# One semaphore for each tile of chosen rows, and one product of the third last unit moved, at the end of the second expert layer

**Profile.** One profiled execution on the slowest core, in us unless ns is written; L12 is line 12 of the kernel. 1 busy time (PEld: TensorE's weight loads), 2 busy tenths in 40 slices (PEclk: granted clock), 3 DMA queues, 4 the chain that ended last, 5 costly groups with the idle time before them and its releaser, 6 DMA issues.

```text
span 835.9 us, 12448 instructions
## 1 busy us (share of the span) xinstructions
PE 729.3 (87%) x3753; PEld 469.5 (56%) x3756; DVE 406.8 (49%) x928; ACT 290.1 (35%) x725; POOL 153.6 (18%) x153
## 2 busy tenths in 40 slices
PE   4799996999989999979899899998289799798685
PEld 3344442776966444674587788787255465354332
DVE  6687885712776611265526882433862112122137
ACT  3778784404533232502304633312023232121110
POOL 1012122000022043410300000000126444242010
PEclk9899999999997999859999999999589999899898
DMA  8300000000006889771100010003989999989653
GB/s 282 111 0 0 1 0 0 1 1 1 1 1 220 335 281 373 233 220 51 51 2 1 0 51 1 1 1 137 400 327 396 407 407 399 400 316 410 248 183 127
DMA packets 51155, 133.34 MB, mean 160 GB/s; under 512 B 9466, under 2 KB 10378, under 8 KB 51104
## 3 DMA queue, kind: packets, MB, share of 16 engines
q1 hardware_dynamic: 43984, 120.06, 37.9%
q0 software_dynamic: 7120, 12.61, 5.1%
HBM read 120.31 MB, written 20.97 MB: 169 GB/s over the span
## 4 chain that ended last, share of the span: by engine, by line
PE 65%; DMA 17%; DVE 9%; issue 3%; SPq 2%; ACT 2%; POOL 1%; DVEq 1%; POOLq 0%; ACTq 0%
PE PS L968 15%; DMA acc_scratch<-H,ic_pair 5%; PE PS L1000 5%; PE PS L935 5%; PE PS L1058 4%; DMA W<-in_L_ffn_W_dram 4%; PE PS L1060 4%; PE PS L1330 4%; PE PS L1402 3%; PE PS L1070 3%; PE PS L1389 3%; DMA CT<-in_L_ffn_W_dram 2%; PE PS L1211 2%; DMA later<-in_L_ffn_W_dram 2%; PE PS L1089 2%
## 5 line engine op out<-in xcount | busy, mean ns | idle before, releaser
L1678 DVE TENSOR_SCALAR XN<-iota_h,edge_c 128x1024 f16 x156 | 67.4, 493 | 19.5 <-PE PS L1060 16.5
L566 POOL DMA_INDIRECT XN<-tok_scratch,rows_i x31 | 32.0, 1031 | 222.7 <-DVE rows_i L2031 207.5
L935 PE MATMUL PS<-ident,XN 128*128 128x128 f32 x274 | 50.8, 314 | 23.9 <-DVE XN L1575 16.3
L935 PEld LDWEIGHTS PS<-ident,XN 128*128 128x128 f32 x274 | 39.4, 192 | 55.3 <-issue 46.1
L1058 PE MATMUL PS<-XN,B 128*128 x156 | 60.7, 389 | 6.4 <-DVE XN L1678 3.3
L1060 PE MATMUL PS<-XN,B 128*128 x156 | 60.7, 389 | 0.0
L1892 DVE COPY B<-PS 128x512 f32<-128x512 f32 x31 | 21.4, 691 | 74.5 <-PE PS L1389 46.9
L632 ACT ACTIVATE sd<-mv,epsc 128x1 f32<-128x1 f32 x40 | 11.6, 293 | 109.6 <-DVE mv L1560 78.7
L574 POOL DMA_INDIRECT chosen_scratch<-B,rows_i x31 | 31.2, 1008 | 88.9 <-DVE B L1892 77.1
L515 POOL TENSOR_TENSOR X<-X,BC 128x512 f32<-128x512 f32 x16 | 20.4, 1294 | 134.7 <-DVE XN L1575 134.7
L872 ACT ACTIVATE XN<-PS,BC 128x32 f32<-128x32 f32 (+1 forms) x88 | 17.6, 306 | 67.9 <-PE PS L935 67.9
(11 more groups left out here) (401 smaller groups left out, 1619.8 us busy)
## 6 DMA issues: line engine op xcount, KB each, us to landing
later<-in_L_ffn_W_dram SPq DMA_DIRECT2D x48, 512.0 KB, 10.6
W<-in_L_ffn_W_dram SPq DMA_DIRECT2D x42, 512.0 KB, 13.5
CT<-in_L_ffn_W_dram SPq DMA_DIRECT2D x40, 512.0 KB, 15.5
later<-in_L_ffn_w_dram SPq DMA_DIRECT2D x20, 512.0 KB, 8.2
W<-in_L_ffn_w_dram SPq DMA_DIRECT2D x12, 512.0 KB, 9.9
CT<-chosen_scratch SPq DMA_DIRECT2D x8, 512.0 KB, 7.7
W<-in_L_mix_w_qkv_dram SPq DMA_DIRECT2D x3, 1024.0 KB, 11.5
X<-in_x_dram SPq DMA_DIRECT2D x4, 512.0 KB, 5.5
```

The source lines that it names most:

```text
L566: pool.indirect_dma_start(G1[u], None, toks[1], bass.IndirectOffsetOnAxis(ap=rows_i[:, 0, c:c + 1], axis=0), bounds_check=N - 1, oob_is_er ...
L935: return pe.transpose(PS[0:w, bank, c0:c0 + rows], in_, ident[0:rows, 0:rows])
L1678: ins = dve.tensor_scalar(onehot_s[:, ds((v & 1) * 4 + j, 1), :], iota_h[:, :], edge_c[:, 0, ds(group * 4 + j, 1)], None, ALU.is_equal)
```

**Old kernel.**

| what | value |
|---|---|
| median of 3 runs | 835.88 us (832.21 to 837.18) |
| profiled execution, its own time | 837.82 us |
| span of the profiled execution | 835.9 us |
| granted TensorE clock, mean of the span | 0.932 |
| PE busy | 729.3 us (87%) |
| DVE busy | 406.8 us (49%) |
| ACT busy | 290.1 us (35%) |
| DMA, mean over the span | 160 GB/s |

**Reference program.**

```python
probs = jax.nn.softmax(x @ Wg + bg, axis=-1)
topk_vals, topk_idx = jax.lax.top_k(probs, K)                      # K = 2, E = 64
sparse_w = jnp.sum(jax.nn.one_hot(topk_idx, E) * topk_vals[..., None], axis=-2)
h = jax.nn.relu(jnp.einsum('bsd,edh->bseh', x, W1) + b1)           # 512 -> 256
expert_out = jnp.einsum('bseh,ehd->bsed', h, W2) + b2              # 256 -> 512
out = jnp.einsum('bse,bsed->bsd', sparse_w, expert_out) + x
mu = out.mean(-1, keepdims=True)
var = ((out - mu) ** 2).mean(-1, keepdims=True)
x = x + (out - mu) * jax.lax.rsqrt(var + EPS) * gamma + beta
```

**Patch.** Each of the 8 transfers of chosen rows gets a semaphore of its own (those of earlier loads, at counts that go on from there), and tile `m` waits for its own transfer only. For the third last unit, TensorE forms the second product ahead of the next unit's first product instead of behind it, and VectorE copies it out ahead of that unit's hidden rows. The other units keep their order.

```diff
             for m in range(T):
                 sp.dma_start(YG[m], chosen_d.rearrange("(c t p) d -> p t c d", c=2, p=P)[:, m]
-                             ).then_inc(S(f"x_in{(m + 1) // 2 if m < 7 else 3}"), 16)
+                             ).then_inc(S(f"x_in{m}" if m < U else f"ew{m + U}_in1"), 16)
...
                 if at_ + 1 < NS:
                     if at_ == 2:
                         pe.wait_ge(*count("rows_ready", 4))
+                    if at_ == NS - 3:
+                        rows_out1(at_)
                     hidden1(at_ + 1)
-                rows_out1(at_)
+                if at_ != NS - 3:
+                    rows_out1(at_)
                 if at_ + 1 < NS:
                     hidden_T1(at_ + 1)
...
             for m in range(T):
-                q = (m + 1) // 2 if m < 7 else 3
-                pe.wait_ge(*count(f"x_in{q}", 48 + 16 * (1, 2, 2, 3)[q]))
+                if m < U:
+                    pe.wait_ge(*count(f"x_in{m}", 64))
+                else:
+                    pe.wait_ge(*count(f"ew{m + U}_in1", 32 * len(range(m + U, LAST, R1)) + 16))
                 pe.wait_ge(*count("diag_ready", m + 1))
...
             for at_ in range(NS):
+                if at_ == NS - 3:
+                    unit_out(at_)
                 if 0 < at_ < NS - 1:
                     keep_hidden1(at_ + 1)
-                unit_out(at_)
+                if at_ != NS - 3:
+                    unit_out(at_)
```

**Forecast.** The prediction took the kernel's end as one chain, from the second last unit's weights to VectorE's eight normalisations. Savings of 1.1 + 3.3 us and 0.2 us for the clock make 4.6 us: 831.3 us, range 828.5 to 834.8 us.

**After the run.** Run time stayed within half a per cent, down by 0.48%.

| what | before | after |
|---|---|---|
| median, 20 runs each | 835.97 us (831.39 to 843.06) | 832.63 us (828.15 to 837.1) |
| ratio after / before | | 0.9952 (0.9931 to 0.9974) |
| profiled execution, its own time | 837.82 us | 832.87 us |
| its span | 835.9 us | 830.8 us |
| PE busy | 729.3 us | 728.4 us |

The kernel is 0.48% faster, 4.0 us by the ratio (0.0048 x 835.97), with an interval of 2.2 to 5.8 us; the two medians differ by 3.3 us and the two spans by 5.1 us. At the first product behind the last wait for weights the two traces are 0.3 us apart (788.63 and 788.95 us). The difference arises behind it, in two places.

A forecast was written before the change was run, and what follows sets the result against it.

The forecast's parts named there:

- The product fits into the wait: Third last unit's second product, 1.91 us, fits into TensorE's 2.79 us idle wait for the second last unit's weights.
- Net gain 1.1 us: Moving that product into the wait saves 1.91 us, less some 0.8 us for VectorE's copy and hand-overs coming into the open.
- 0.2 us for the clock: At the wait for the second last unit's weights, shorter idle time may keep TensorE's clock up, worth 0.2 us more.
- Transfer 1 should land about midway, ... so tile 1 would be ready: Final sum: transfer 1 lands about midway between 807.4 and 811.6, tile 1 ready by 811.5, before VectorE finishes tile 0 at 812.0.
- I take the whole 3.27 us away: Final sum: with a semaphore for each tile, VectorE's whole 3.27 us wait for tile 1 behind tile 0 goes.
- The later tiles' semaphores bring nothing more: Tiles after tile 1: VectorE is already the bound, 2.5 us a tile against TensorE's 2.0 us, so no further gain.
- The strongest way to a loss: Final sum: tiles 1 and 2 land nearly together, gaps keep TensorE's clock low; two more 3.7 us tiles cost 2.4 us, giving 838 us.

**Why the prediction was right.**

The kernel went from 835.97 to 832.63 us, a ratio of 0.9952 (0.9931 to 0.9974), about 4.0 us less by the ratio and 3.3 us by the medians, where 4.6 us less were forecast (831.3 us). The mechanism was right in both places: a product moved into an idle wait of TensorE, and a tile that no longer waits for the transfer of the next one. Two terms of the sum were mis-sized, in opposite ways; that the total came out close is in part luck.

**Main cause, first half.** The second product of the third last unit was moved into TensorE's wait for the last unit but one's weights. From the start of the product behind that wait to the end of the last unit's product TensorE took 11.0 to 11.9 us in the five traces with nothing in the wait, 8.79 us after the change and 8.63 us with the move alone. With the product formed twice, once in the wait and once in its old place, it took 9.73 us. That splits the gain: about 1.0 us is the work off the path (1.9 us less the copy that it used to cover), and 1.27 us and more is the clock.

- The product fits into the wait: right. It started without idle time in front of it and left 1.01 us of the wait.
- "Net gain 1.1 us" for the move itself: right. It measured 0.94 and 1.10 us.
- "0.2 us for the clock": mis-sized. It was 1.27 us between the two profiled executions: the first product behind the wait took 3.20 us at a granted clock of 0.59 before and 1.93 us at 1.00 after. The condition given for it, a shorter idle time, was not needed either: with the move alone 2.85 us of idle time were left behind the moved product, and the clock stayed at 1.00. The row for it stood in the trace of before, 3.20 us for 32 instructions, but the sum gave the clock only a token. The Trainium skill ("TensorE: Matmul & The Clock Gate", Part 1) says that "the default state is throttled, and activity releases the throttle"; the traces agree as far as they go, since in all three with the product in the wait the clock stayed at 1.00 and in all five with an empty wait of 2.4 to 4.7 us the next product took 3.2 to 3.6 us.

**Main cause, second half.** Tile 1 no longer waits for tile 2's transfer. Three traces have tile 2's transfer on a semaphore of its own (this kernel, the eight semaphores alone, tile 2's alone), and in all three VectorE goes through its 8 tiles without idle time. With eight semaphores alone the ratio is 0.9965 (0.9935 to 0.9994).

- "Transfer 1 should land about midway, ... so tile 1 would be ready" before VectorE is done with tile 0: right. The sum ran without a break behind tile 0.
- "I take the whole 3.27 us away": right for the execution that I read, mis-sized for the kernel. In four traces with the shared semaphore and nothing else in that gap, VectorE waited 3.27, 0.29, 0.46 and 1.12 us, 1.3 us on average. The pair landed 4.2 us behind transfer 0 in the first and 2.95 to 3.8 us behind it in the others; only in the first did the clock fall too. From the start of tile 1's sum to VectorE's statistics of it took 3.71 us there and 2.02 us with the move alone, so about 1.7 of the 3.27 us were the clock and the rest the late pair. The step that failed is that one profiled wait was taken for the usual one.
- "The later tiles' semaphores bring nothing more": right. In the one trace with tiles 3 and 4 and tiles 5 to 7 still sharing, TensorE waited 0.32 us at tile 5 and VectorE nowhere.
- The strongest way to a loss, small new gaps that hold TensorE at the low clock: it did not come about after the change. The sum of all 8 tiles took 14.0 us in one piece at a clock of 1.00.

By the traces the average kernel gains some 2.6 us in the first half (a mean of 11.3 us in the five traces with an empty wait, less 8.7 us) and 1.3 us in the second, 3.9 us in all, close to the 4.0 us of the ratio. The two profiled executions differ by 5.1 us, as the one of before had the longest of the four waits at tile 1. That the averages of so few traces meet the ratio is a fit, not a proof: the ratios of the partial changes, 0.9955 to 0.9981, each have an interval of 0.3 to 0.4% on either side and don't rank them. Eight semaphores alone and the move alone, 0.9965 and 0.9961, add up to 6.2 us, more than both together gave, and the kernel with the product formed twice reached 0.9955, 3.8 us, where its trace shows 1.3 to 1.6 us in that stretch. These three ratios were taken against the same executions of the kernel before, so an error in those is in all of them. So the times show that the whole is faster, by 2.2 to 5.8 us; how the gain divides between the halves is read from the traces alone.

The Trainium skill ("DMA: Bandwidth & Descriptors", "Why a DMA increments its semaphore by 16 and not by 1") says that up to 16 engines finish a transfer independently and each adds to the semaphore, so that with two transfers on one semaphore only the full count of both tells that either has landed. No run here tried a smaller count; that tile 1 was held by tile 2's transfer is shown by the run that took this one transfer off the shared semaphore.

**What to carry to other kernels.**

Where the engine behind a queue of transfers is the bound, give each early transfer its own semaphore up to the point where the transfers are ahead of that engine; here that was one transfer, and in the trace with the others still shared they cost VectorE nothing. Work moved into TensorE's wait is worth its own time less what it had covered, plus what the low clock takes from the product behind the wait, as long as the wait still ends when it did: read that product's duration against the same product at full clock, 1.93 us against 3.20 us here. A wait on a transfer that stands once in one profile is one draw; look at a second trace of the same kernel before its full length goes into a sum.

**What the hardware showed that I had not expected.**

- Repeating 1.9 us of useless matmuls in a wait made the work behind it 1.27 us shorter: the first product took 1.93 us instead of 3.20 us.
- Idle time alone doesn't tell whether the clock falls. Behind 2.85 us of idle time, with the moved product ahead of it, the product took 1.93 us at a clock of 1.00; behind 2.42 and 2.66 us with nothing moved in, 3.59 and 3.34 us. One unit earlier in the second trace of before, 2.47 us of idle time was followed by a fast product, 1.93 us. What decides between these is not shown. Behind tile 0's sum the first trace of before shows 2.25 us of idle time at a clock of 1.00 and then 0.54 under tile 1; 1.80 us in another trace had no such effect.
- Eight transfers of 512 KB, issued the same way, landed with their second and third 2.95 to 4.2 us behind the first, from one execution to the next. While tile 0 was summed the DMA engines moved 333 and 347 GB/s in the two traces with the late pairs (4.2 and 3.8 us) and 387 and 395 GB/s in the two with the early ones (3.1 and 2.95 us). Why the rate differed is open.
